# Operand strips copied in two halves, and the maxima of the lower rows begun with the next group

### What does this kernel compute?

```python
q, k, v = split_heads(x @ Wq.T + bq), split_heads(x @ Wk.T + bk), split_heads(x @ Wv.T + bv)
q_lr = jnp.einsum('bhtd,hdr->bhtr', q, Wq_lsr)          # 8 sequences, 16 heads, 1024 rows, rank 32
k_lr = jnp.einsum('bhtd,hdr->bhtr', k, Wk_lsr)
scores = jnp.einsum('bhir,bhjr->bhij', q_lr, k_lr) * scale
attn = softmax(where(causal_mask, -inf, scores))
x = _layernorm(x + (attn @ v) @ Wo.T + bo)
...                                                      # router, 16 experts (fc1, gelu, fc2), gates
x = _layernorm(x + ffn(x))
```

### What does the change do?

The copies of a strip are split into columns 0 to 511 (rows 0 to 511 of the sequence) and 512 to 1023. The projections come in the order query and key of the lower half, then of the upper half. The lower strips of all heads are copied as soon as the first two are split and the eighth step of scores (k = 7) is made; the upper ones after the last. The 48 maximum products of a group are ordered as 16 of the lower rows (four of each head), then 8 of each head's upper rows, and 12 of them stand in the first ten places of the group. The reciprocals of the group before stand at places 2, 6, 10 and 14 in place of 0, 4, 4 and 5. Four small semaphores elsewhere are merged into others.

```diff
     for h in range(HG):
         out += [(h, it, it, 0, (it + 1) * P) for it in range(4)]
+    for h in range(HG):
         out += [(h, it, it, 0, HALF) for it in range(4, TT)]
         out += [(h, it + 4, it, HALF, (it + 1) * P - HALF) for it in range(4, TT)]
...
-MAX_AFTER = (0, 0, 0, 0, 0, 0, 0, 0, 0, 2, 2, 1, 1, 0, 3, 0, 0, 0, 3, 0,
-             2, 0, 3, 1, 0, 0, 2, 0, 1, 2, 0, 1, 2, 1, 2, 0, 0, 2, 1, 1,
-             0, 2, 2, 4, 1, 0, 1, 2, 1, 0, 1, 1, 0, 0, 0, 0, 0, 0, 0, 0)
+MAX_AFTER = (0, 3, 0, 1, 1, 1, 2, 1, 1, 2, 0, 0, 0, 0, 0, 2, 1, 0, 1, 1,
+             1, 0, 2, 1, 1, 0, 1, 1, 1, 1, 2, 0, 1, 2, 2, 0, 0, 2, 1, 0,
+             2, 1, 2, 1, 0, 2, 0, 1, 1, 0, 2, 0, 0, 0, 0, 0, 0, 0, 0, 0)
...
-INVERT_AFTER = ((30, 42, 45, 45), (0, 4, 4, 5))
+INVERT_AFTER = ((30, 36, 42, 45), (2, 6, 10, 14))
+LOWER_READ_AT = 7
...
+            def strips(b, slot, part, lead=False, heads=range(HG)):
...
                 if 0 in heads:
-                    await_parts(sp, sp_passed, b, slot, lead)
+                    await_parts(sp, sp_passed, b, slot, part, lead)
                     if not lead:
-                        plain(sp, st_full, (b * GROUPS + slot + 1) * NE * HG, sp_passed)
+                        read = (b * GROUPS + slot) * NE + (NE if part else LOWER_READ_AT + 1)
+                        plain(sp, st_full, read * HG, sp_passed)
+                cols = slice(part * HALF, (part + 1) * HALF)
...
-                        sp.dma_start(raw(q_ops[dst, g % 2, h, :]), nat[src, Q_STRIPS[s], :]).then_inc(strips_sent[h], 16)
-                        sp.dma_start(raw(k_ops[dst, g % 2, h, :]), nat[src, 2 + K_STRIPS[s], :]).then_inc(strips_sent[h], 16)
+                        sp.dma_start(raw(q_ops[dst, g % 2, h, cols]), nat[src, Q_STRIPS[s], cols]).then_inc(sent[part][h], 16)
+                        sp.dma_start(raw(k_ops[dst, g % 2, h, cols]), nat[src, 2 + K_STRIPS[s], cols]).then_inc(sent[part][h], 16)
...
                 if more:
                     load_x(b + 1, b * GROUPS + GROUPS)
-                    strips(b, GROUPS - 2)
+                    strips(b, GROUPS - 2, 0)
+                    strips(b, GROUPS - 2, 1)
                     load_w(1)
+                    strips(b, GROUPS - 1, 0)
                 for t in range(TT):
                     store(b, t)
                     if more and t < HG:
-                        strips(b, GROUPS - 1, heads=(t,))
+                        strips(b, GROUPS - 1, 1, heads=(t,))
...
-                        which, hh = i // 2, i % 2
+                        hh, which = i // 2, i % 2
...
-                        if item[2] % 12 == 0:
-
-                            pe.wait_ge(strips_sent[h], (1 if lead else nxt + g + 1) * STRIPS)
+                        if item[2] < LOWER_PIECES and item[2] % (LOWER_PIECES // 2) == 0:
+                            pe.wait_ge(lower_sent[h // 2], (1 if lead else nxt + g + 1) * 2 * STRIPS)
+                        if item[2] >= LOWER_PIECES and item[2] % UPPER_PIECES == 0:
+                            pe.wait_ge(upper_sent[h], (1 if lead else nxt + g + 1) * STRIPS)
```

More of the change, by code:

```diff
@@ L185, in max_steps @@
     return out
+LOWER_PIECES = 4 * HG
+UPPER_PIECES = 8
 PROB_BUFS = 4
@@ L326, in build_attention @@
         masked = sem("masked")
-        consts, strip_zero, strips_filled, own_zeros, ident_ready = sem("consts"), sem("strip_zero"), sem("strips_filled"), sem("own_zeros"), sem("ident_ready")
+        consts, strip_zero, strips_filled, own_zeros = sem("consts"), sem("strip_zero"), sem("strips_filled"), sem("own_zeros")
         x_in, x_split, w_in = sem("x_in"), sem("x_split"), sem("w_in")
@@ L331, in build_attention @@
         sp_passed, pool_passed, dve_passed = sem("sp_passed"), sem("pool_passed"), sem("dve_passed")
-        strips_sent = [sem(f"strips_sent{h}") for h in range(HG)]
+        lower_sent = [sem(f"lower_sent{h}") for h in range(0, HG, 2)]
+        upper_sent = [sem(f"upper_sent{h}") for h in range(HG)]
         st_full, exp_done, pv_done, normed = sem("st_full"), sem("exp_done"), sem("pv_done"), sem("normed")
@@ L344, in build_attention @@
         STRIPS = 16 * 2 * len(Q_STRIPS)
+        sent = ([lower_sent[h // 2] for h in range(HG)], upper_sent)
+        ALL_SENT = (2 * STRIPS, STRIPS)
         steps, maxes = attend_steps(), max_steps()
@@ L400, in seen_by, with await_parts @@
             return (last_seen if b == NB - 1 else batch_seen)[item]
-        def await_parts(eng, passed, b, g, lead=False):
+        def await_parts(eng, passed, b, g, part, lead=False):
             _, at, off = scope(b, lead)
-            for i in (2, 3):
+            for i in (2 * part, 2 * part + 1):
                 bank, turn = at[("proj", g, i)]
@@ L418, in load_x @@
             def load_x(b, n):
-                for h in range(HG):
-                    sp.wait_ge(strips_sent[h], n * STRIPS)
+                for part, each in zip((lower_sent, upper_sent), ALL_SENT):
+                    for semaphore in part:
+                        sp.wait_ge(semaphore, n * each)
                 sp.dma_start(nat[:], xT_dram.rearrange("(c p) t -> p c t", p=P)[:, :, bass.ds(b * T, T)]
@@ L427, in load_w @@
                 sp.dma_start(raw(wqk[:]), scratch["wqk"][g].rearrange("p (k c n) -> p k c n", k=4, c=DC)).then_inc(w_in, 16)
-            def strips(b, slot, lead=False, heads=range(HG)):
+            def strips(b, slot, part, lead=False, heads=range(HG)):
                 g = (slot + AHEAD) % GROUPS
                 if 0 in heads:
-                    await_parts(sp, sp_passed, b, slot, lead)
+                    await_parts(sp, sp_passed, b, slot, part, lead)
                     if not lead:
-                        plain(sp, st_full, (b * GROUPS + slot + 1) * NE * HG, sp_passed)
+                        read = (b * GROUPS + slot) * NE + (NE if part else LOWER_READ_AT + 1)
+                        plain(sp, st_full, read * HG, sp_passed)
+                cols = slice(part * HALF, (part + 1) * HALF)
                 for h in heads:
@@ L446, in run @@
                 for slot in range(GROUPS - AHEAD):
-                    strips(b, slot)
+                    strips(b, slot, 0)
+                    strips(b, slot, 1)
                     if more or slot + 1 < GROUPS - AHEAD:
@@ L486, in _ @@
                     sp.dma_start(rb[q * DH:q * DH + E_N, :], w["rb"].rearrange("(e a) -> e a", a=1)).then_inc(router_in, 16)
-            await_parts(sp, sp_passed, 0, GROUPS - 2, True)
+            await_parts(sp, sp_passed, 0, GROUPS - 2, 0, True)
+            await_parts(sp, sp_passed, 0, GROUPS - 2, 1, True)
             load_w(1)
-            strips(0, GROUPS - 2, True)
-            strips(0, GROUPS - 1, True)
+            for slot in (GROUPS - 2, GROUPS - 1):
+                strips(0, slot, 0, True)
+                strips(0, slot, 1, True)
             load_w(2)
@@ L509, in _ @@
             pool.affine_select(out=ident[:], in_=ident[:], compare_op=ALU.not_equal, fill=1.0, base=0,
-                               pattern=[[-1, P]], channel_multiplier=1).then_inc(ident_ready, 1)
-            pool.wait_ge(ident_ready, 1)
+                               pattern=[[-1, P]], channel_multiplier=1).then_inc(own_zeros, 1)
+            pool.wait_ge(own_zeros, 3)
             pool.affine_select(out=mask_q[:, HALF - P:HALF], in_=mask_q[:, HALF - P:HALF], compare_op=ALU.is_ge,
@@ L729, in run @@
                             if not lead or g == GROUPS - 1:
-                                for h in range(HG):
-                                    act.wait_ge(strips_sent[h], (1 if lead else b * GROUPS + g + AHEAD) * STRIPS)
+                                for part, each in zip((lower_sent, upper_sent), ALL_SENT):
+                                    for semaphore in part:
+                                        act.wait_ge(semaphore, (1 if lead else b * GROUPS + g + AHEAD) * each)
                         gn = (g + AHEAD) % GROUPS
@@ L1323, in build_experts @@
         h_full, gelu_done, h_hi, h_lo, fc2_done = sem("h_full"), sem("gelu_done"), sem("h_hi"), sem("h_lo"), sem("fc2_done")
-        y_copied, out_ready, scattered, consts, zeroed = (sem("y_copied"), sem("out_ready"), sem("scattered"),
-                                                          sem("m_consts"), sem("m_zeroed"))
+        y_copied, out_ready, scattered, consts = (sem("y_copied"), sem("out_ready"), sem("scattered"), sem("m_consts"))
         z_in = [sem(f"f_in{b}") for b in range(Z_BUFS)]
@@ L1446, in _ @@
             pool.memset(eps[:], EPS).then_inc(eps_ready, 1)
-            pool.memset(ident[:], 0.0).then_inc(zeroed, 1)
-            pool.wait_ge(zeroed, 1)
+            pool.memset(ident[:], 0.0).then_inc(consts, 1)
+            pool.wait_ge(consts, 1)
             pool.affine_select(out=ident[:], in_=ident[:], compare_op=ALU.not_equal, fill=1.0, base=0,
@@ L1513, in token_hi @@
                 act.activation(xe[:, r, HI, c, :], ps_t[:, c % 2, 0:CAP], ACT.Copy).then_inc(xe_hi, 1)
-            act.wait_ge(consts, 1)
```

(3 more changed lines are left out.)

### What does the profiler show before the change?

One profiled execution on the slowest core, in us unless ns is written; L12 is line 12 of the kernel. 1 busy time (PEld: TensorE's weight loads), 2 busy tenths in 40 slices (PEclk: granted clock), 3 DMA queues, 4 the chain that ended last, 5 costly groups with the idle time before them and its releaser, 6 DMA issues. The chain is left out here.

```text
span 4004.8 us, 56465 instructions
## 1 busy us (share of the span) xinstructions
PE 3661.8 (91%) x20457; PEld 2508.7 (63%) x20457; DVE 2291.9 (57%) x5022; ACT 1476.8 (37%) x2763; POOL 658.8 (16%) x852
## 2 busy tenths in 40 slices
PE   4899999999999999999999716799999999999995
PEld 3555555555555555555555306688888888888884
DVE  2576665765665666656657376344544444445456
ACT  1243443443444434434434302333333333333335
POOL 2022121121121221211211200011111111111113
PEclk7999999999999999999999855899999999999997
DMA  5134233233433351433233200433444333334458
GB/s 164 43 106 133 60 96 117 50 105 101 107 81 88 88 143 49 107 106 74 82 101 75 75 0 6 145 117 121 124 128 123 119 117 116 121 117 128 123 167 307
DMA packets 188919, 423.54 MB, mean 106 GB/s; under 512 B 39840, under 2 KB 42912, under 8 KB 180512
## 3 DMA queue, kind: packets, MB, share of 16 engines
q1 hardware_dynamic: 162032, 367.97, 29.9%
q0 software_dynamic: 14400, 35.14, 4.4%
q10 hardware_dynamic: 12288, 17.83, 1.5%
HBM read 246.75 MB, written 72.38 MB: 80 GB/s over the span
## 5 line engine op out<-in xcount | busy, mean ns | idle before, releaser
L795 ACT ACTIVATE probs<-scores_t 128x512 f32<-128x512 f32 (+3 forms) x1536 | 662.3, 497 | 618.3 <-PE scores_t L665 564.9
L1717 PE MATMUL m_ps_h<-m_tokens_t,m_w_parts 128*128 128x512 f32 x3072 | 740.6, 391 | 1.6 <-DVE m_tokens_t L1599 1.6
L1717 PE MATMUL m_ps_y<-m_w_parts,m_hidden_parts 128*128 128x512 f32 x3072 | 737.4, 390 | 0.6
L1717 PEld LDWEIGHTS m_ps_y<-m_w_parts,m_hidden_parts 128*128 128x128 f32 x3072 | 575.4, 188 | 125.8 <-issue 6.2
L1717 PEld LDWEIGHTS m_ps_h<-m_tokens_t,m_w_parts 128*128 128x128 f32 x3072 | 576.1, 188 | 120.3 <-issue 2.0
L851 DVE CUSTOM_DVE_ANT_0 shared_banks<-shared_banks,mask_q_rows 128x128 f32<-128x128 f32 (+3 forms) x1024 | 478.9, 514 | 252.5 <-PE shared_banks L622 247.3
L622 PE MATMUL shared_banks<-k_operands,q_operands 96*128 96x512 f32 (+3 forms) x1536 | 501.9, 385 | 42.5 <-DVE max_slots L851 17.9
L665 PE MATMUL scores_t<-q_operands,k_operands 128*128 128x512 f32 (+3 forms) x1536 | 489.2, 376 | 35.1 <-ACT probs L795 27.0
L622 PEld LDWEIGHTS shared_banks<-k_operands,q_operands 96*128 96x128 f32 x1536 | 280.0, 191 | 302.1 <-issue 115.3
L1535 ACT ACTIVATE m_hidden<-m_ps_h,m_b 128x512 f32<-128x512 f32 x256 | 176.6, 690 | 792.1 <-PE m_ps_h L1717 779.0
L528 POOL TENSOR_SCALAR_AFFINE_SELECT probs<-probs 128x256 f32<-128x256 f32 x512 | 219.9, 432 | 1374.7 <-ACT probs L795 1373.9
(11 more groups left out here) (218 smaller groups left out, 3211.9 us busy)
## 6 DMA issues: line engine op xcount, KB each, us to landing
m_w_raw<-in_w1T SPq DMA_DIRECT2D x64, 1024.0 KB, 5.2
m_w_raw<-in_w2T SPq DMA_DIRECT2D x64, 1024.0 KB, 7.5
q_operands<-natural SPq DMA_DIRECT2D x384, 128.0 KB, 2.5
k_operands<-natural SPq DMA_DIRECT2D x384, 128.0 KB, 2.5
wqk_group<-scratch_wqk SPq DMA_DIRECT2D x32, 1024.0 KB, 6.0
natural<-in_xT SPq DMA_DIRECT2D x8, 2048.0 KB, 9.5
x_residual<-in_x ACTq DMA_DIRECT2D x64, 256.0 KB, 2.9
scratch_x<-probs SPq DMA_DIRECT2D x64, 256.0 KB, 2.2
```

What stands on the lines that cost most here:

```text
L795: act.activation(probs[:, slot_of(k, h // 2), h % 2, c0:HALF], st[:, (HG * k + h) % SCORE_BANKS, c0:HALF], ACT.Exp, scale=SCALE).then_inc( ...
L1717: mm = pe.matmul(bank, a, b, start=(first and n == 0), stop=(final and n == len(pairs) - 1))
```

### What were the times without the change?

| | us |
|---|---|
| median of 3 runs | 4002.01 |
| profiled execution, its own time | 4006.51 |
| its span in the profile | 4004.8 |
| PE busy | 3661.8 (91%) |
| DVE busy | 2291.9 (57%) |
| ACT busy | 1476.8 (37%) |
| in 70 to 2130 us (attention): PE, DVE, ACT busy | 1978.60, 1293.57, 868.04 |

### Did it help?

Slower: a run takes 1.3% more time than it did.

The changed kernel takes 4053.91 us (median of 4 runs, 4052.0 to 4055.18) against 3999.33 us before (median of 4 runs). The ratio is 1.0131, with a 95% interval from 1.0111 to 1.0152: slower by 1.3%, where a gain of 0.7% was forecast.

A forecast was written before the change was run, and what follows sets the result against it. TensorE bounds attention except at a group's start. Per group 1.7 us slack plus 0.4 copy wait, less 0.8 to 1.0, leaves 1.1: 34 us over 31 groups; lead-in returns 6. 4002 less 28 is 3974 us, range 3940 to 4012.

The forecast's parts named there:

- The slack at a group's start: Start of each attention group: eight exponentials pace five later score products, hiding about 1.7 us of TensorE slack for early maxima.
- VectorE's hindrance: Start of each group: four reciprocals of 3.39 us and nine maxima on VectorE hold the first weighing back by 0.8 us.
- The pace of the copies: Lower half copies start some 11 us before the group; at 0.57 us each the last lands near 475, in time.
- the copy waits of before: Maximum products' wait for copies, 12.2 us in all, would mostly go; counted as 0.4 us gained per group.
- the way to the other side: Halves issue 0.63 us apart, ninth maximum waits 2 us every group, time 4025 us; slower by over 0.3% had chance 0.13.
- the lead-in: Ahead of the first group: twice as many copies stand there, giving back some 6 us of the gain.

### Why was the prediction wrong?

The forecast was 3974 us (3940 to 4012), faster with a chance of 0.68; measured were 4053.91 against 3999.33. The main cause of the slowdown is the number of copies. SyncE issues one each 0.63 us, whether it carries 128 or 64 KB, so cutting 24 copies into 48 made each group's copying last 30 us where it had lasted 15. With the order of work of the change left as it is and only the number brought back to 24 (part of the strips left out) the kernel took 3908.84 us, 145 us less than the changed one and 2.3% less than the kernel before. That brought the bytes down too, but bytes alone don't make the difference: 24 copies of 128 KB and 48 of 64 KB carry the same.

- **The slack at a group's start is there: right, and undersized.** The prediction said that eight exponentials pace TensorE at the start of a group and that early maxima can use 1.7 us of it, 1.1 us net per group. With 24 copies per group, the early maxima against the old places are worth 60.9 us, 2.0 us for each of 31 groups: a group takes 50.1 us in place of 52.1.
- **VectorE's hindrance: of the right size, its share not separated.** The prediction let the maxima on VectorE hold the first weighing back by 0.8 to 1.0 us. Without late copies the first weighing starts 4.5 us after the group (453.63 to 458.16), against 3.5 us before (470.40 to 473.90), with one short wait of 0.42 us for VectorE on the way; what the rest of this 1.0 us is wasn't separated. But moving the ninth to twelfth maximum beside the last reciprocal raised the waits for VectorE from 11.8 to 32.6 us and the kernel stayed at 4050.81 us, so the places matter.
- **The pace of the copies: this is the step that failed.** The prediction put 0.57 us on each half copy and had the last lower one land "near 475, just when the ninth maximum wants it". It was 0.63 us, the same as with 128 KB: 24 issues took 14.5 us at the even step and up to 15.8 us where one of them lasted over 1 us, as in 15 of 23 groups; 24 whole ones take 14.5 to 15.9 outside the tail. They did start ahead of the group as said (10.5 us, said were 11). But the last landed 6 to 7.4 us after the group's start where it had to be there at 4.5, and the ninth maximum product waited 1.65 to 3.0 us in 23 groups, 53.4 us in all, where the prediction let the copy waits of before, 12.2 us, mostly go. The prediction named this as the way to the other side, but priced it at 4025 us. In the trace of before the issues of 128 KB stand 0.63 us apart at a DMA share of 0.91, so that bytes might have set the step; with 64 KB the share is 0.46 and the step is the same.
- **The clock behind the wait: not in the sum.** Where the wait was 2.60 us the clock was granted at 0.50 afterwards and the weighing took 1.94 us in place of 1.07; that group took 55.1 us. Of two groups that waited 1.65 us, the one that kept the clock at 1.00 took 52.0 us, the one that got 0.50 took 54.7. With eight products whose result nobody reads put into the wait, the clock held, groups 1 and 3 took 52.7 and 52.9 us in place of 53.9 and 54.6, and the attention stage behind its first group was 20.3 us shorter with more work done. (That kernel's total, 4063.08 us, was no better, since TensorE waited more in the later experts' stage, for a reason that stays open.)
- **Everything else that stands behind the copies: missed.** The prediction gave 6 us to the lead-in (the work ahead of the first group); the first group ended 12.9 us late, as ScalarE waited 25.4 us for copies there and not 13.1. And it had no term for the next sequence's load, which may start only when group 1's copies are out: it went out 24 us into group 2 in place of 18. With half copies and the old places, where no maximum is early, these two alone brought the kernel to 4045.55 us, with group 2 at 63.0 us against 59.1. Whole strips in the lead-in alone brought the first score product from 162.4 to 146.9 us, but only 4.6 us to the time: the waits in the groups grew from 53.4 to 58.9 us in that execution, in which 20 of the 23 groups met a long issue.

The Trainium skill, "Perfetto Trace Analysis", section "DMA Optimizations", says that splitting DMAs may let some start sooner and the whole end sooner if the DMA engines are generally idle. Here they were busy for 0.34 of the attention stage before the change (0.91 only while whole copies ran) and the halves did start sooner, yet the whole ended later. The Trainium skill, "Perfetto Trace Analysis", section "What 'DMA-bound' means", names the issuing engine's sequencer as a bound of its own, to be seen by solid DMA slices on its track; the trace agrees, with issues of 0.59 us standing 0.63 us apart for 30 us on end.

### What carries over to other kernels?

Before a copy is cut in parts, read how far apart the issues of its queue stand and whether that follows their bytes: if it doesn't, time is the number of copies times the step, and all that waits for the last one (loads into the same buffer, the lead-in, the next user) moves with it. When work is put into slack ahead of a wait in an in-order queue, price the wait with what stands behind it, the granted clock among it. A change made of a good and a bad half is told apart by a two by two: here the order was worth 61 us with 24 copies and cost 8 us with 48, and the doubled number cost 145 us with the new order and 76 us with the old.

### What did the runs show of the hardware?

Issues from SyncE's queue of SBUF to SBUF copies over 32 partitions last 0.59 us in the middle with 128 KB and with 64 KB; the time to landing fell only from 2.5 to 2.0 us. A few issues last longer, 21 of 768 over 1 us in the kernel before and 41 of 1536 in the changed one, up to nearly 2 us. A wait of TensorE of 2.60 us was enough to have the clock granted at 0.50 behind it, and the same work then took 1.94 us in place of 1.07; of two waits of 1.65 us one had this behind it and the other not. Eight products whose result nobody reads, put into such a wait, shortened the part of the stage that they stand in by 20 us, while a stage that has none of them had 22.9 us of waits for which the profile names no cause, in place of 4.0.
